# A kernel of three gated graph steps and masked attention: the last two loop iterations put under one written-out order

### What is the reference?

```python
h = x
for _ in range(3):
    a = adj @ h                       # a_in and a_out both use adj
    av = concatenate([a, a], -1)
    z = sigmoid(av @ w3.T + b3 + h @ u3.T + c3)
    r = sigmoid(av @ w4.T + b4 + h @ u3.T + c3)
    hv = tanh(av @ w5.T + b5 + (r * h) @ u5.T + c5)
    h = (1 - z) * h + z * hv
x1 = layernorm(x + h)
q, k, v = heads of x1 @ Wq + bq, x1 @ Wk + bk, x1 @ Wv + bv      # 8 heads of 32
scores = q @ k.T / sqrt(32) + (1 - adj) * -1e9
y = layernorm(x1 + softmax(scores) @ v @ Wo + bo)
```

### What does the change do?

The loop runs one iteration less, and the final lists of all engines take over from there. They cover three pairs now (lags 0, 1 and 2) in place of two, and their order is another than that of the loop followed by the old final lists. The splits of a next pair's input (xT_hi, x_hi, xT_lo, x_lo) are not in the new lists, and neither is the load that fetched pair 0 once more behind pair 15. The order of the last pair's stack transfers is as before.

```diff
--- before.py
+++ after.py
@@ -86,43 +86,76 @@
 
 
 TENSOR_FINAL = in_order("""
-    w:20 wl:20 z:21 w:21 wl:21 score:14+1 score:15+1 t:20 t:21 score:16+1 mix:07+1 score:17+1 vv:10+1
-    x1:00 tr:10+1 x1:10 k:00 k:10 q:00 st:10+1 st:11+1 q:10 st:12+1 st:13+1 st:14+1 o:00+1 ol:00+1
-    st:15+1 st:16+1 st:17+1 score:00 score:01 score:02 score:10 tri:10+1 score:11 score:03 score:12
-    score:13 score:04 score:05 mix:13+1 score:06 score:14 score:07 score:15 mix:17+1 score:16 tr:00
-    score:17 vv:00 tr:10 o:10+1 ol:10+1 tri:00 st:00 st:01 st:02 st:10 st:03 st:11 tri:10 st:12 st:04
-    st:05 st:13 st:14 vv:10 st:06 st:15 mix:03 st:16 st:07 st:17 mix:13 mix:07 mix:17 o:00 ol:00 o:10
-    ol:10
+    w:20+1 wl:20+1 z:21+1 score:14+2 score:15+2 w:21+1 wl:21+1 score:16+2 mix:07+2 score:17+2 u:00
+    t:20+1 ul:00 t:21+1 u:01 vv:10+2 tr:10+2 o:00+2 ul:01 a:00 a:01 x1:00+1 ol:00+2 r:00 st:10+2 st:11+2
+    k:00+1 r:01 st:12+2 rl:00 rl:01 st:13+2 q:00+1 st:14+2 z:00 st:15+2 v:00 st:16+2 st:17+2 v:01 w:00
+    wl:00 z:01 tri:10+2 w:01 wl:01 mix:13+2 mix:17+2 t:00 score:00+1 t:01 score:01+1 u:10 u:11
+    score:02+1 score:03+1 a:10 a:11 score:04+1 score:05+1 ul:10 ul:11 r:10 score:06+1 rl:10 r:11
+    score:07+1 rl:11 z:10 tr:00+1 v:10 vv:00+1 z:11 w:10 x1:10+1 wl:10 st:00+1 st:01+1 v:11 w:11 st:02+1
+    wl:11 k:10+1 st:03+1 st:04+1 o:10+2 ol:10+2 t:10 t:11 st:05+1 q:10+1 u:20 a:20 ul:20 st:06+1 st:07+1
+    a:21 u:21 ul:21 r:20 rl:20 r:21 rl:21 z:20 z:21 score:10+1 score:11+1 v:20 score:12+1 w:20
+    score:13+1 wl:20 v:21 score:14+1 w:21 wl:21 score:15+1 tri:00+1 score:16+1 t:20 t:21 mix:03+1
+    mix:07+1 score:17+1 vv:10+1 tr:10+1 x1:00 x1:10 k:00 k:10 st:10+1 st:11+1 q:00 q:10 st:12+1 st:13+1
+    o:00+1 st:14+1 st:15+1 ol:00+1 st:16+1 st:17+1 tri:10+1 score:00 score:01 mix:13+1 score:02 score:10
+    score:11 score:03 score:12 score:13 score:04 score:05 mix:17+1 score:06 score:07 score:14 score:15
+    score:16 tr:00 score:17 vv:00 tr:10 o:10+1 ol:10+1 tri:00 st:00 st:01 st:02 st:03 st:10 tri:10 st:11
+    st:04 st:05 st:12 st:13 st:06 st:14 mix:03 st:15 st:07 st:16 vv:10 st:17 mix:07 mix:13 mix:17 o:00
+    ol:00 o:10 ol:10
 """)
 SCALAR_FINAL = in_order("""
-    exp2:12+1 cand:20 exp:13+1 z_tanh:21 exp2:13+1 cand:21 exp:14+1 exp2:14+1 exp:15+1 exp2:15+1
-    x1T_hi:00 exp:16+1 rows_hi:10+1 x1T_hi:10 k_hi:00 exp2:16+1 exp:17+1 k_hi:10 exp2:17+1 q_hi:00
...
-    expT:01 expT:02 expT:10 rows:10 expT:11 expT:03 expT:12 expT:04 expT:13 expT:14 expT:05 expT:06
-    expT:15 expT:07 expT:16 expT:17 oT_hi:00 oT_hi:10
+    exp2:12+2 exp:13+2 cand:20+1 exp2:13+2 z_tanh:21+1 exp:14+2 exp2:14+2 cand:21+1 exp:15+2 exp2:15+2
...
+    a_hi:21 expT:05+1 r_tanh:20 r_tanh:21 rh_hi:20 z_tanh:20 exp2:07+1 rh_hi:21 expT:06+1 exp:10+1
+    exp2:10+1 exp:11+1 z_tanh:21 exp2:11+1 exp:12+1 exp2:12+1 cand:20 exp:13+1 exp2:13+1 cand:21
+    exp:14+1 rows:00+1 exp2:14+1 expT:07+1 exp:15+1 exp2:15+1 rows_hi:10+1 exp:16+1 x1T_hi:00 exp2:16+1
+    x1T_hi:10 k_hi:00 k_hi:10 expT:10+1 oT_hi:00+1 q_hi:00 expT:11+1 q_hi:10 exp:17+1 exp2:17+1
+    expT:12+1 expT:13+1 expT:14+1 rows:10+1 expT:15+1 expT:16+1 expT:17+1 exp:00 exp2:00 exp:01 exp2:01
+    exp:02 exp2:02 exp:10 exp2:10 exp:11 exp2:11 exp:03 exp:12 exp2:03 exp:04 exp2:04 exp2:12 exp:05
+    exp2:05 exp:13 exp2:13 exp:14 exp2:14 rows_hi:00 exp:15 exp2:15 exp:06 exp2:06 exp:07 oT_hi:10+1
+    rows_hi:10 exp2:07 exp:16 exp2:16 rows:00 exp:17 exp2:17 expT:00 expT:01 rows:10 expT:02 expT:10
+    expT:11 expT:03 expT:12 expT:04 expT:13 expT:05 expT:14 expT:06 expT:07 expT:15 expT:16 expT:17
+    oT_hi:00 oT_hi:10
 """)
 VECTOR_FINAL = in_order("""
-    mask2:12+1 mask:13+1 mask2:13+1 m:20 h_new:20 mask:14+1 m:21 h_new:21 mask2:14+1 mask:15+1 y1:20
-    mask2:15+1 mask:16+1 mask2:16+1 norm1:20 mask:17+1 vb:10+1 mask2:17+1 x1T_lo:00 oT:00+1 rows_lo:10+1
-    x1T_lo:10 k_lo:00 k_lo:10 tmask:10+1 tmask:11+1 q_lo:00 tmask:12+1 tmask:13+1 oT_lo:00+1 q_lo:10
-    tmask:14+1 tmask:15+1 y2:00+1 rcp:10+1 tmask:16+1 tmask:17+1 norm2:00+1 mask:00 mask2:00 mask:01
...
-    tmask:04 tmask:13 tmask:05 tmask:14 tmask:06 vb:10 tmask:15 tmask:07 tmask:16 tmask:17 norm2:10+1
-    oT:00 oT:10 oT_lo:00 oT_lo:10 y2:00 y2:10 norm2:00 norm2:10
+    mask2:12+2 mask:13+2 mask2:13+2 m:20+1 mask:14+2 mask2:14+2 mask:15+2 h_new:20+1 mask2:15+2
+    mask:16+2 m:21+1 mask2:16+2 h_new:21+1 mask:17+2 oT:00+2 mask2:17+2 y1:20+1 rows_lo:10+2 vb:10+2
...
+    norm2:00+2 rh:20 rh:21 mask:10+1 mask2:10+1 mask:11+1 mask2:11+1 mask:12+1 mask2:12+1 mask:13+1
+    mask2:13+1 m:20 mask:14+1 rcp:00+1 h_new:20 mask2:14+1 mask:15+1 m:21 h_new:21 mask2:15+1 mask:16+1
+    y1:20 mask2:16+1 mask:17+1 mask2:17+1 norm1:20 vb:10+1 rows_lo:10+1 x1T_lo:00 x1T_lo:10 norm2:10+2
+    oT:00+1 k_lo:00 tmask:10+1 k_lo:10 oT_lo:00+1 tmask:11+1 tmask:12+1 q_lo:00 rcp:10+1 tmask:13+1
+    tmask:14+1 q_lo:10 tmask:15+1 y2:00+1 tmask:16+1 norm2:00+1 tmask:17+1 mask:00 mask2:00 mask:01
+    mask2:01 mask:02 mask2:02 mask:10 mask2:10 mask:11 mask:03 mask2:11 mask:12 mask2:03 mask2:12
+    mask:13 mask:04 mask2:04 mask:05 mask2:05 mask2:13 mask:06 mask2:06 mask:14 mask:07 mask2:14
...
+    norm2:10+1 oT_lo:00 oT:10 oT_lo:10 y2:00 y2:10 norm2:00 norm2:10
 """)
 POOL_FINAL = in_order("""
...
 DMA_FINAL = in_order("""
-    mx:10+1 k_sh:00 k_sh:01 q_sh:00 k_sh:10 q_sh:10 k_st:00 q_st:00 q_sh:01 k_st:10 q_st:10 k_sh:11
-    q_sh:11 k_st:01 q_st:01 k_st:11 q_st:11 inv:10+1 store:00+1 mx:00 mx:10 inv:00 inv:10 store:10+1
-    store:00 store:10
+    mx:10+2 k_sh:00+1 q_sh:00+1 k_st:00+1 q_sh:01+1 q_st:00+1 k_sh:01+1 q_st:01+1 k_st:01+1 inv:10+2
+    mx:00+1 k_sh:10+1 q_sh:10+1 k_st:10+1 k_sh:11+1 q_sh:11+1 q_st:10+1 k_st:11+1 q_st:11+1 store:00+2
+    inv:00+1 mx:10+1 store:10+2 k_sh:00 k_sh:01 q_sh:00 k_sh:10 q_sh:10 k_st:00 q_st:00 q_sh:01 k_st:10
+    q_st:10 k_sh:11 q_sh:11 k_st:01 q_st:01 k_st:11 q_st:11 inv:10+1 store:00+1 mx:00 mx:10 inv:00
+    inv:10 store:10+1 store:00 store:10
 """)
@@ -386,9 +419,9 @@
 
             for k in range(LAGS):
                 body(pairs_of(k), plan)
-            with engine.Fori(0, PAIRS - LAGS) as j:
+            with engine.Fori(0, PAIRS - LAGS - 1) as j:
                 body([j + 3, j + 2, j + 1], plan)
-            body(pairs_of(PAIRS)[1:], final)
+            body(pairs_of(PAIRS - 1), final)
 
         block = ctx.enter_context(nc.Block())
 
@@ -460,7 +493,7 @@
                         continue
                     if name == "xload":
                         free_input(j)
-                        load_pair(0 if isinstance(j, int) and j == PAIRS - 1 else j + 1)
+                        load_pair(j + 1)
                     L, at = lane_of(j, b)
                     if name == "q_sh":
                         sp.wait_ge(L.q_hi_made, at(1, 0))
@@ -511,8 +544,7 @@
                 body(pairs_of(k), DMA_ORDER)
             with sp.Fori(0, PAIRS - LAGS - 1) as j:
                 body([j + 3, j + 2, j + 1], DMA_ORDER)
-            body(pairs_of(PAIRS - 1), DMA_ORDER)
-            body(pairs_of(PAIRS)[1:], DMA_FINAL)
+            body(pairs_of(PAIRS - 1), DMA_FINAL)
             for b in range(PAIR):
```

More of the change, by code:

```diff
@@ L96 @@
+    ol:00 o:10 ol:10
 """)
 SCALAR_FINAL = in_order("""
-    exp2:12+1 cand:20 exp:13+1 z_tanh:21 exp2:13+1 cand:21 exp:14+1 exp2:14+1 exp:15+1 exp2:15+1
-    x1T_hi:00 exp:16+1 rows_hi:10+1 x1T_hi:10 k_hi:00 exp2:16+1 exp:17+1 k_hi:10 exp2:17+1 q_hi:00
-    expT:10+1 expT:11+1 q_hi:10 oT_hi:00+1 expT:12+1 expT:13+1 expT:14+1 expT:15+1 expT:16+1 expT:17+1
-    exp:00 exp2:00 exp:01 exp2:01 exp:02 rows:10+1 exp2:02 exp:10 exp2:10 exp:03 exp:11 exp2:03 exp2:11
-    exp:12 exp:04 exp2:04 exp:05 exp2:12 exp2:05 exp:13 exp2:13 exp:14 exp2:14 rows_hi:00 exp:15 exp2:15
@@ L103 @@
-    exp:06 oT_hi:10+1 exp2:06 exp:07 rows_hi:10 exp2:07 exp:16 rows:00 exp2:16 exp:17 exp2:17 expT:00
-    expT:01 expT:02 expT:10 rows:10 expT:11 expT:03 expT:12 expT:04 expT:13 expT:14 expT:05 expT:06
-    expT:15 expT:07 expT:16 expT:17 oT_hi:00 oT_hi:10
+    exp2:12+2 exp:13+2 cand:20+1 exp2:13+2 z_tanh:21+1 exp:14+2 exp2:14+2 cand:21+1 exp:15+2 exp2:15+2
+    exp:16+2 exp2:16+2 exp:17+2 oT_hi:00+2 rows_hi:10+2 exp2:17+2 a_hi:00 a_hi:01 x1T_hi:00+1 expT:10+2
+    k_hi:00+1 expT:11+2 r_tanh:00 expT:12+2 expT:13+2 q_hi:00+1 r_tanh:01 z_tanh:00 rh_hi:00 rh_hi:01
@@ new lines @@
+    expT:14+2 expT:15+2 cand:00 expT:16+2 z_tanh:01 rows:10+2 expT:17+2 cand:01 hT_hi:00 hT_hi:01
+    h_hi:00 exp:00+1 h_hi:01 exp2:00+1 exp:01+1 exp2:01+1 exp:02+1 a_hi:10 exp2:02+1 a_hi:11 exp:03+1
+    exp2:03+1 exp:04+1 exp2:04+1 exp:05+1 r_tanh:10 exp2:05+1 rh_hi:10 rows_hi:00+1 r_tanh:11 exp:06+1
+    exp2:06+1 rh_hi:11 z_tanh:10 oT_hi:10+2 z_tanh:11 x1T_hi:10+1 cand:10 expT:00+1 exp:07+1 expT:01+1
+    cand:11 expT:02+1 k_hi:10+1 expT:03+1 hT_hi:10 hT_hi:11 h_hi:10 h_hi:11 expT:04+1 q_hi:10+1 a_hi:20
@@ L109 @@
-    mask2:15+1 mask:16+1 mask2:16+1 norm1:20 mask:17+1 vb:10+1 mask2:17+1 x1T_lo:00 oT:00+1 rows_lo:10+1
```

(37 more changed lines are left out.)

### What did one profiled run look like?

One profiled execution on the slowest core, in us unless ns is written; L12 is line 12 of the kernel. 1 busy time (PEld: TensorE's weight loads), 2 busy tenths in 40 slices (PEclk: granted clock), 3 DMA queues, 4 the chain that ended last, 5 costly groups with the idle time before them and its releaser, 6 DMA issues.

```text
span 1346.3 us, 27814 instructions
## 1 busy us (share of the span) xinstructions
PE 1289.3 (96%) x8256; PEld 1079.8 (80%) x8256; DVE 1047.2 (78%) x2703; ACT 907.7 (67%) x2223; POOL 412.4 (31%) x391
## 2 busy tenths in 40 slices
PE   6989999999999999999999999999999999999876
PEld 5768878888888888888888888888888888888755
DVE  5457878778887887878778886887878778787877
ACT  4547667775767767676775776767666775766665
POOL 2332432243233322432243234223423232243201
PEclk9999999999999999999999999999999999999977
DMA  5024243444324444242454334334332444424374
GB/s 166 15 47 79 29 82 59 64 95 57 57 46 83 71 63 92 32 74 54 62 94 63 61 40 90 61 62 94 46 64 48 62 93 63 76 32 87 57 111 41
DMA packets 100059, 89.91 MB, mean 67 GB/s; under 512 B 12716, under 2 KB 100012, under 8 KB 100024
## 3 DMA queue, kind: packets, MB, share of 16 engines
q1 hardware_dynamic: 100024, 89.48, 38.7%
HBM read 21.77 MB, written 8.39 MB: 22 GB/s over the span
## 4 chain that ended last, share of the span: by engine, by line
PE 60%; SPq 12%; issue 8%; DMA 5%; POOL 3%; DVE 3%; ACT 2%; POOLq 0%; DVEq 0%; ACTq 0%
PE gate_bank L532 38%; SPq L453 6%; PE score_bank L532 6%; SPq L500 5%; DMA q_stack<-qT_lo 4%; PE score_bank L657 4%; PE mix_bank L704 3%; PE gate_bank L602 2%; PE mix_bank L532 2%; PE flip_bank L689 1%; DVE x L990 1%; PE score_bank L619 1%; POOL kept L1124 1%; PE score_bank L689 1%; POOL rstd L1129 1%
## 5 line engine op out<-in xcount | busy, mean ns | idle before, releaser
L1113 POOL TENSOR_TENSOR rhT_lo<-rhT,rhT_hi 128x512 fp32r<-128x512 f32 x96 | 123.3, 1298 | 665.7 <-ACT rhT_hi L736 665.6
L821 ACT ACTIVATE stage<-stage,stat 128x256 f32<-128x256 f32 x496 | 246.9, 501 | 60.1 <-DVE stat L1031 59.5
L1031 DVE CUSTOM_DVE_ANT_0 stage<-score_bank,mask 128x256 f32<-128x256 f32 x496 | 189.0, 420 | 71.0 <-PE score_bank L657 63.5
L532 PE MATMUL gate_bank<-aT_hi,w_hi 128*128 128x512 f32 x576 | 230.6, 400 | 1.9 <-DVE w_lo L888 1.7
L532 PE MATMUL gate_bank<-aT_hi,w_lo 128*128 128x512 f32 x576 | 227.6, 395 | 0.0
L532 PE MATMUL gate_bank<-aT_lo,w_hi 128*128 128x512 f32 x576 | 178.3, 395 | 0.0
L835 ACT ACTIVATE probsT<-stage 128x512 f32<-128x512 f32 x248 | 150.2, 624 | 18.0 <-DVE stage L1044 17.9
L532 PEld LDWEIGHTS gate_bank<-aT_hi,w_hi 128*128 128x128 f32 x576 | 108.3, 188 | 23.7 <-issue 2.1
L532 PEld LDWEIGHTS gate_bank<-aT_lo,w_hi 128*128 128x128 f32 x576 | 107.2, 188 | 24.7
L532 PEld LDWEIGHTS gate_bank<-aT_hi,w_lo 128*128 128x128 f32 x576 | 108.5, 188 | 20.6
L657 PEld LDWEIGHTS score_bank<-k_stack,q_stack 96*128 96x128 f32 x496 | 82.9, 193 | 42.9 <-DMA q_stack<-qT_lo 18.9
(11 more groups left out here) (204 smaller groups left out, 3349.4 us busy)
## 6 DMA issues: line engine op xcount, KB each, us to landing
k_stack<-kT_hi SPq DMA_DIRECT2D x124, 128.0 KB, 3.7
q_stack<-qT_hi SPq DMA_DIRECT2D x124, 128.0 KB, 3.4
xT_in<-xT SPq DMA_DIRECT2D x34, 256.0 KB, 3.1
x_in<-x SPq DMA_DIRECT2D x34, 256.0 KB, 3.7
out<-y SPq DMA_DIRECT2D x32, 256.0 KB, 3.5
k_stack<-kT_lo SPq DMA_DIRECT2D x62, 128.0 KB, 4.0
q_stack<-qT_lo SPq DMA_DIRECT2D x62, 128.0 KB, 3.9
stage<-inverse_rows SPq DMA_DIRECT2D x248, 32.0 KB, 4.4
```

What stands on the lines that cost most here:

```text
L532: last = nc.tensor.matmul(psum, left_at(left[l], c), right_at(right[r], c), start=(start and n == 0), stop=(stop and n == wanted[-1]), ski ...
L821: nc.scalar.activation(L.neg_scores[:, h % 2, n, :], L.neg_scores[:, h % 2, n, :], ACT.Exp, scale=-1.0, bias=L.stat[b][:, n, 0, h:h + 1], ...
L1031: nc.vector.tensor_tensor_reduce(out=L.neg_scores[:, h % 2, n, :], in0=L.score_bank[h % 2][:, n * N:(n + 1) * N], in1=mask[:, n, :], scale ...
L1113: nc.gpsimd.tensor_tensor(rhT_lo[:, c, :], rhT[:, c, :], rhT_hi[:, c, :].bitcast(f32), ALU.subtract).then_inc(rh_lo_made, 1)
```

### What were the times without the change?

| | |
|---|---|
| time, median of 3 runs | 1349.9 us (1348.46 to 1351.39) |
| profiled execution, its own time | 1348.22 us |
| its span in the profile | 1346.3 us |
| TensorE matmuls busy (PE) | 1289.3 us, 96% |
| VectorE busy (DVE) | 1047.2 us, 78% |
| ScalarE busy (ACT) | 907.7 us, 67% |
| GpSimd busy (POOL) | 412.4 us, 31% |

### What was predicted before the run?

The prediction took TensorE to bound the loop. Terms of about 1 us, up to 1.9 us (half perhaps taken back) and some 0.5 us were summed to about 3 us, giving 1347.0 us, from 1342.5 to 1350.8.

### Did it help?

The edit hardly moved the run time (-0.38%).

The changed kernel takes 1344.05 us (median of 6 runs, 1342.26 to 1344.79) against 1349.08 us (median of 6 runs, 1347.58 to 1351.39). The ratio is 0.9962, with a 95% interval from 0.9951 to 0.9972: about 5 us faster. The profiled execution took 1344.55 us, its span is 1342.8 us; TensorE's matmuls are busy for 1287.5 us (96%), VectorE for 1043.8 us (78%), ScalarE for 905.5 us (67%), GpSimd for 412.0 us (31%).

The account below looks back on a forecast made before the run.

Parts of the forecast that it names:

- TensorE bounds, and only its idle time can be won: Loop: matmuls busy 80.93 of 82.00 us; with matmuls unchanged, only TensorE's idle time in the last two iterations can be won.
- The splits and the load that fall away: Four split pairs and an unused pair's load sit where TensorE has work queued; their removal was counted as nothing.
- Head 5's mask ahead of the last pair's statistics, and the mix of four heads behind the transposes of its new state: Around the last pair's statistics: these moves bring its normalised rows, and the train of stack transfers, about 1 us earlier.
- Smaller waits at the border between the two iterations: At the border between the last two iterations: smaller waits give some 0.5 us.
- One mix leaves the place behind the last transfer: Tail: a 1.87 us mix falls into the transfer wait, winning up to 1.9 us; VectorE and ScalarE may take back half.
- The strongest way to a slower kernel: Last pair's first batch: flipped scores delay its transfers 2 us or more, clock falls earlier, about 1353 us; slower: chance 0.12.

### Why was the prediction right, and where its sizes were off?

**The main cause, outright.** The change makes the kernel about 5 us faster because the new orders keep TensorE supplied in the last two iterations. Most of it is made ahead of the transposes of the last pair's normalised rows: with the new orders up to there and the old ones behind, the kernel took 1345.61 us against 1349.25 us. In that stretch TensorE's idle time fell from 6.17 to 3.39 us. The rest, as far as it can be told, is made behind them: with the new orders only from there on, it took 1347.86 us against 1349.25 us, which alone is not clear of noise (ratio 0.9983 to 1.0005).

**TensorE bounds, and only its idle time can be won: right.** The matmuls are the same, and 2.78 of the 3.23 us that the stretch up to the transposes lost are idle time of TensorE.

**The splits and the load that fall away are worth nothing: right.** With them away and the old orders written out, the kernel took 1349.49 us against 1349.25 us. VectorE and ScalarE were 2.5 and 2.1 us less busy over 165 us, and TensorE reached the transposes no earlier: its two longest waits for VectorE, 2.6 and 1.1 us, stayed as they were.

**Head 5's mask ahead of the last pair's statistics, and the mix of four heads behind the transposes of its new state, bring about 1 us: right in size, as far as one trace tells.** These two moves alone brought the transposes of the normalised rows 0.83 us forward against the kernel before, and 1.75 us against the kernel with the old orders written out, to which alone they were added. The wait of 2.60 us before the scores of head 7 went, but 1.86 us stood before the product after them.

**Smaller waits at the border between the two iterations give some 0.5 us: this is the term that was mis-sized.** It was all that the forecast allowed up to the transposes beside the two moves, and from the kernel with these moves alone to the changed one it measured 2.40 us. At least 1.00 us of the gain does not lie at the border but within the first of the two iterations, for which the forecast had no term. Three parts can be read between the kernel before and the changed one: TensorE's 1.00 us of idle time from 1186 to 1262 us went to nothing, among it the 0.63 us wait for a stack; the wait for the last candidates before the transposes fell from 1.08 to 0.47 us; and matmuls were busy for 0.45 us less. I had looked for the gain in the stretch where the idle time was large, from 1266 us on, and had counted nothing for the full stretch ahead of it. What single edit makes these 2.4 us is not settled, and may be no single one. Moving one mix and the first transposes ahead of the first scores in TensorE's list alone removed the stack wait and put one of 1.13 us for VectorE in its place; new orders on one side of the middle alone made the kernel 2.4 to 4.9 us slower, with waits of 3 to 4.7 us at the seam.

**One mix leaves the place behind the last transfer, for up to 1.9 us, half of it taken back: the mix moved as forecast, its worth is not isolated.** I counted about 0.95 us. The mix ran at 1295.78 us, inside the wait for transfers. From the score that needs the last stack to the first flipped score of the last pair it took 14.73 us for 15.68 us, 0.95 us less, and to the end 39.82 us for 41.49 us, 1.67 us less. That the mix alone did this is not shown: no kernel moved it alone, the whole tail was written anew, and the granted clock over this part was 0.80 for 0.71. The same part is 39.78 us with the new tail alone, but with the old tail it ranges from 40.00 to 42.67 us over the kernels, and why is open. The transfers kept their order, and most of the idle time there stayed, as forecast.

**The strongest way to a slower kernel, that two flipped scores ahead of the query product push the transfers back: it did not happen through them.** The stretch from the transposes to the last-stack score did grow, from 27.63 to 28.19 us. But the kernel with the same new tail behind the old orders has 26.89 us there, with the flipped scores ahead of the query product as well. What differs is where the fall of the clock lies. Windows of the changed kernel over the 5 us from the transposes on:

```profile
1274.79:1279.79 5.00, 4.44 (x19) 4.04 (x20) 3.40 (x7) 2.38 (x7) 0.00 (x0) 0.50 0.18 15
```

Windows of the kernel with the new tail alone, over its 5 us:

```profile
1278.43:1283.43 5.00, 3.90 (x32) 3.46 (x31) 3.72 (x8) 3.15 (x9) 0.00 (x0) 1.00 0.06 15
```

The changed kernel is granted 0.50, the level of 1.2 GHz, just where the key product stands on the path; before, it was 0.72 over the same 5 us. But the other kernels do not escape the fall. Windows of the stretches at the lower level, first of before, then of the changed kernel, then of that with the new tail alone:

```profile
1276.50:1279.80 3.30, 3.03 (x16) 2.45 (x14) 2.65 (x9) 1.34 (x4) 0.00 (x0) 0.50 0.00 0
```

```profile
1274.00:1280.60 6.60, 5.94 (x27) 5.01 (x25) 4.19 (x9) 2.78 (x8) 0.00 (x0) 0.50 0.33 50
```

```profile
1275.10:1278.30 3.20, 3.20 (x15) 2.91 (x15) 2.36 (x10) 0.24 (x2) 0.37 (x1) 0.51 0.00 0
```

With the new tail alone the fall lies ahead of the transposes (1278.43 us), in the stretch up to them; in the changed kernel it lasts twice as long as in either of the others, and covers the key product. Ahead of it TensorE had stood idle for 1.55 us at the mask of the last head, before for 2.60 us ahead of the scores of head 7. Why it lasted longer is not shown. The key was ready for copying 5.46 us behind the first transposes (1280.25 less 1274.79 us), with the new tail alone 4.04 us behind them (1282.47 less 1278.43 us), and before 4.31 us (1281.49 less 1277.18 us). So against before the fall took back up to 1.2 us of the gain, in this execution; that it does so in every execution is not shown.

**The sum.** Forecast: 3 us, 1347.0 us, though its terms as given (1 us, half of 1.9 us, 0.5 us) add up to 2.5 us and only with most of the 1.9 us to 3 us. Measured: 5 us, 1344.05 us. By the aligned traces: 3.23 us up to the transposes, less 0.56 us from there to the last-stack score, plus 1.67 us behind it, together 4.3 us; the further 0.7 us of the medians are within their interval. The mechanism held: what was won is mostly idle time of TensorE in the last two iterations. Of its sizes, the waits were counted 1.9 us too small and the part behind the last transfer 0.7 us too small, and the 0.6 us lost behind the transposes had no term.

### What carries over to other kernels?

When an engine is the bound and 98% busy in a stretch, its last idle microsecond per iteration still counts, so sum the small waits of the full stretches before looking at the tail. Orders of several engines are one plan: here a move in TensorE's list alone only moved the wait, and a seam between two working orders cost more than either had gained. Removing 2.5 and 2.1 us of work from two engines that were not the bound moved nothing by itself. And a stretch measured from one trace is a rough measure: the same old tail took 40.00 to 42.67 us, so a gain of about 1 us there needs a kernel that moves nothing else.

### What did the runs show of the hardware?

The fall of the clock shows in single matmuls. Timeline of the changed kernel, the key product of the side batch and then that of the main batch:

```profile
1277.67 0.41 PE L564 MATMUL gate_bank<-h_hi,wk_lo 128*128 128x256 f32 x1
1277.88 0.41 PE L564 MATMUL gate_bank<-h_hi,wk_hi 128*128 128x256 f32 x1
...
1281.02 0.28 PE L564 MATMUL score_bank<-x1T_hi,wk_hi 128*128 128x256 f32 x1
1281.14 0.28 PE L564 MATMUL score_bank<-x1T_hi,wk_lo 128*128 128x256 f32 x1
```

Starts are 0.21 us apart in the stretch at 1.2 GHz and 0.12 us apart at 2.4 GHz, for 256 columns. The Trainium skill, TensorE: Matmul & The Clock Gate (Wait — 56ns, not 53.3ns?), puts the distance of back-to-back starts at N ÷ 1.2 GHz at the lower level and N ÷ 2.4 GHz plus about 2.5 ns at the upper one, an estimate of 0.213 and 0.109 us here; the first agrees, the second is a little under the rows. Twelve such matmuls stand in one key product, so one product at the lower level costs about 1.1 us more (12 times 0.09 us), as much as either of the gains that the forecast had counted.
